# Batch 0's input norm in two halves, x on two queues, K and V of batch 0 in four banks

## The diff under test

The input norm of batch 0 becomes two norms of two tiles each, with their own inverse root on GpSimd. The second half of x is issued from ScalarE's queue. K and V of batch 0 go to four banks, with the queries and the states of batch 0 in other banks than before. V's weights are cast on ScalarE instead of VectorE, ahead of the copy out of the first turned half. The first two tiles are multiplied in the order zH by wH, zL by wH, zH by wL, with the transposes of the other two tiles between the second and the third. GpSimd waits for the front rows of the norm before it makes the low half of K's weights. The 13 and 3 dummy products become 8, 2, 2 and 2, of which two groups wait for the variance and the inverse root.

```diff
 GROUPS = EXPERTS // 4
 W_GROUPS = 6
 GROUP = CHUNKS // W_GROUPS
-NORMS = 4 * BATCHES + 1
-LN_ATT, LN_X1, LN_MOE = (2, 4), (3, 5), (6, 7)
-LN_LAST = (7, 8)
+NORMS = 4 * BATCHES + 2
+LN_IN = (0, 1, 2)
+LN_ATT, LN_X1, LN_MOE = (3, 5), (4, 6), (7,)
+LN_LAST = (8, 9)
 LN_EPS = 1e-5
 QKV = 3 * D_MODEL
 KV_POOL = 2
...
         def a_bank(b, n):
             return psum[:, 4 * b + n, :]
+        def kv_bank(b, t):
+            return a_bank(b, t if b == 0 else t % 2)
+
+        def q_bank(b, m):
+            return a_bank(b, (0, 3)[m] if b == 0 else 2 + m)
+
+        def state_bank(b, m):
+            return a_bank(b, 1 + m if b == 0 else m)
+
         def logits_T(b):
             return y_sb[0:2 * EXPERTS, b].rearrange("p t d -> p (t d)")[:, 0:TOKENS]
...
             return t == TILES - 1 or banks[b][t + 1] != banks[b][t]
         FIRST = 16
-        WARM_START, WARM_Y = 13, 3
+        WARM_START, WARM_STEP = 8, 2
         x_in = [[sem(f"x_in{b}_{n}") for n in range(2)] for b in range(BATCHES)]
         wq_in = sem("wq_in")
...
                     tiles = slice(2 * n, 2 * n + 2)
                     sp.dma_start(x_sb[:, b, tiles], rows[:, tiles]).then_inc(x_in[b][n], 16)
-            load_x(0)
+            sp.dma_start(x_sb[:, 0, 0:2], x0_rows[:, 0:2]).then_inc(x_in[0][0], 16)
             sp.dma_start(w_att[:, :, D_MODEL:2 * D_MODEL], w_qkvo[:, :, D_MODEL:2 * D_MODEL]).then_inc(wk_in, 16)
             sp.dma_start(mats[:, :], c_mats).then_inc(mats_in, 16)
             sp.dma_start(w_att[:, :, 2 * D_MODEL:QKV], w_qkvo[:, :, 2 * D_MODEL:QKV]).then_inc(wv_in, 16)
...
                 if dn is not None:
                     low_dn(dn, 1 - j, s + 1)
-            inverse_root(0)
+            inverse_root(LN_IN[0], slice(0, 2))
+            inverse_root(LN_IN[1], slice(2, TILES))
+            pool.wait_ge(y_front, 2)
             pool.wait_ge(wkH_ready, 1)
             nc.gpsimd.tensor_tensor(wL[:, :, D_MODEL:2 * D_MODEL], w_att[:, :, D_MODEL:2 * D_MODEL],
                                     wH[:, :, D_MODEL:2 * D_MODEL], ALU.subtract).then_inc(wkL_ready, 1)
             pool.wait_ge(wqH_ready, 1)
             nc.gpsimd.tensor_tensor(wL[:, :, 0:D_MODEL], w_att[:, :, 0:D_MODEL], wH[:, :, 0:D_MODEL],
                                     ALU.subtract).then_inc(wqL_ready, 1)
-            inverse_root(1)
+            inverse_root(LN_IN[2])
             low_gu(0, 0, 0)
             low_gu(1, 1, 1)
             inverse_root(LN_ATT[0])
...
             def turn_rows(b):
                 read = (1, 1, 3, 3) if WIDE[b] else (1, 1, 2, 3)
-                turn(y_sb, b, 4 * b, [(o_ready, TILES * b + n + 1) for n in read], oT_psum, WIDE[b])
+                turn(y_sb, b, 4 * b, [(o_ready, TILES * b + n + 1) for n in read], oT_psum, wide=WIDE[b])
             def queries(b, parts=range(KD)):
                 pe.wait_ge(wqL_ready, 1)
+                if b == 0:
+                    pe.wait_ge(kv_biased, 1)
                 for m in parts:
                     r = slice(m * P, (m + 1) * P)
-                    split_product(a_bank(b, 2 + m), [((wH[:, k, r], wL[:, k, r]), (zH[:, b, k, :], zL[:, b, k, :]))
+                    split_product(q_bank(b, m), [((wH[:, k, r], wL[:, k, r]), (zH[:, b, k, :], zL[:, b, k, :]))
                                                      for k in range(KD)]).then_inc(q_psum, 1)
+
+            def turn_first(tiles):
+                turn(y_sb, 0, BANK_TURNED_Y, [(y_front, 1), (y_back, 1), (y_front, 2), (y_back, 2)], yT_psum, tiles, wide=True)
+
+            def first_keys_values():
+
+                r = slice(D_MODEL, QKV)
+                pe.wait_ge(wkH_ready, 1)
+                pe.wait_ge(wvH_ready, 1)
+                pe.wait_ge(yH_ready, 1)
+                for z in (zH, zL):
+                    if z is zL:
+                        pe.wait_ge(yL_ready, 1)
+                    for t in range(2):
+                        for k in range(KD):
+                            product(kv_bank(0, t), z[:, 0, k, t * P:(t + 1) * P], wH[:, k, r], k == 0 and z is zH, False)
+                turn_first(range(2, TILES))
+                pe.wait_ge(wkL_ready, 1)
+                pe.wait_ge(wvL_ready, 1)
+                for t in range(2):
+                    for k in range(KD):
+                        mm = product(kv_bank(0, t), zH[:, 0, k, t * P:(t + 1) * P], wL[:, k, r], False, k == KD - 1)
+                    mm.then_inc(kv_psum, 1)
             def keys_values(b, tiles):
                 r = slice(D_MODEL, QKV)
                 for t in tiles:
-                    if t == 0:
-                        pe.wait_ge(wkL_ready, 1)
-                        pe.wait_ge(wvL_ready, 1)
-                    if t >= 2:
+                    if b == 1 and t >= 2:
                         pe.wait_ge(kv_biased, TILES * b + t - 1)
                     c = slice(t * P, (t + 1) * P)
                     if b == 1:
...
             pe.wait_ge(zeroed, 1)
             warm(WARM_START)
+            pe.wait_ge(ln_var, 1)
+            warm(WARM_STEP)
+            pe.wait_ge(ln_rstd, 1)
+            warm(WARM_STEP)
             pe.wait_ge(mats_in, 16)
-            turn(y_sb, 0, BANK_TURNED_Y, halves(y_front, y_back, 0), yT_psum, wide=True)
-            warm(WARM_Y)
-            keys_values(0, range(TILES))
+            turn_first(range(2))
+            warm(WARM_STEP)
+            first_keys_values()
+            keys_values(0, range(2, TILES))
             queries(0, range(1))
             turn(y_sb, 1, BANK_TURNED_Y, halves(y_front, y_back, 1), yT_psum, wide=True)
             states(0)
...
                                              bias=shift[:, n, t:t + 1]).then_inc(moe_back, 1)
+            act.dma_start(x_sb[:, 0, 2:4], x0_rows[:, 2:4]).then_inc(x_in[0][1], 16)
             act.wait_ge(setup_pool, 1)
             nc.scalar.activation(scratch[:, :], neg_half[:, :], ACT.Relu)
             act.wait_ge(wk_in, 16)
             nc.scalar.copy(wH[:, :, D_MODEL:2 * D_MODEL], w_att[:, :, D_MODEL:2 * D_MODEL]).then_inc(wkH_ready, 1)
-            ln_apply(0, y_sb[:, 0], rows(x_sb, 0), y_back)
-            out_turned(zH, 0, BANK_TURNED_Y, yT_psum, yH_ready, wide=True)
+            ln_apply(LN_IN[0], y_sb[:, 0], rows(x_sb, 0), y_back, range(1, 2))
+            act.wait_ge(wv_in, 16)
+            nc.scalar.copy(wH[:, :, 2 * D_MODEL:QKV], w_att[:, :, 2 * D_MODEL:QKV]).then_inc(wvH_ready, 1)
+            out_turned(zH, 0, BANK_TURNED_Y, yT_psum, yH_ready, wide=True, parts=range(1))
+            ln_apply(LN_IN[1], y_sb[:, 0], rows(x_sb, 0), y_back, range(3, TILES))
+            out_turned(zH, 0, BANK_TURNED_Y, yT_psum, yH_ready, wide=True, parts=range(1, 2))
             act.wait_ge(wq_in, 16)
             nc.scalar.copy(wH[:, :, 0:D_MODEL], w_att[:, :, 0:D_MODEL]).then_inc(wqH_ready, 1)
             act.wait_ge(bq_in, 16)
             act.wait_ge(cols_in, 16)
             keys(0, range(2))
-            ln_apply(1, y_sb[:, 1], rows(x_sb, 1), y_back)
+            ln_apply(LN_IN[2], y_sb[:, 1], rows(x_sb, 1), y_back)
             keys(0, range(2, TILES))
             queries(0, range(1))
             out_turned(zH, 1, BANK_TURNED_Y, yT_psum, yH_ready, wide=True)
...
                 take_stats(n, tiles, range(TILES), ready)
                 variance(n)
-            def ln_apply(n, dst, src, ready):
+            def ln_apply(n, dst, src, ready, which=range(TILES), own_tiles=FRONT):
                 dve.wait_ge(ln_rstd, n + 1)
-                nc.vector.scalar_tensor_tensor(shift[:, n, :], mv[:, n, :, 0], -1.0, rstd[:, n, :],
+                r = slice(which[0], which[-1] + 1)
+                nc.vector.scalar_tensor_tensor(shift[:, n, r], mv[:, n, r, 0], -1.0, rstd[:, n, r],
                                                ALU.mult, ALU.mult).then_inc(shift_ready, 1)
-                for t in FRONT:
+                for t in own_tiles:
                     nc.vector.tensor_scalar(dst[:, t, :], src[t], mv[:, n, t, 0:1], rstd[:, n, t:t + 1],
                                             ALU.subtract, ALU.mult).then_inc(ready, 1)
...
             for b in range(BATCHES):
                 nc.vector.memset(kv[:, b, :, KD:, P:P + 1], 1.0).then_inc(setup_dve, 1)
-            ln_stats(0, rows(x_sb, 0), lambda t: dve.wait_ge(x_in[0][t // 2], 16))
-            ln_apply(0, y_sb[:, 0], rows(x_sb, 0), y_front)
-            dve.wait_ge(wv_in, 16)
+            def x0_here(t):
+                dve.wait_ge(x_in[0][t // 2], 16)
+
+            take_stats(LN_IN[0], rows(x_sb, 0), FRONT, x0_here)
+            variance(LN_IN[0], FRONT)
+            take_stats(LN_IN[1], rows(x_sb, 0), BACK, x0_here)
+            ln_apply(LN_IN[0], y_sb[:, 0], rows(x_sb, 0), y_front, FRONT, range(1))
+            variance(LN_IN[1], BACK)
+            ln_apply(LN_IN[1], y_sb[:, 0], rows(x_sb, 0), y_front, BACK, range(2, 3))
+            low_turned(0, BANK_TURNED_Y, yH_ready, yL_ready, range(1), wide=True)
+            dve.wait_ge(wvH_ready, 1)
             v_cols = slice(2 * D_MODEL, QKV)
```

(45 more changed lines are left out.)

## The program it belongs to

```python
x = x + layernorm(attention(layernorm(x)))      # x: 2 x 512 x 256, f32
x = x + layernorm(moe(layernorm(x)))

# attention, 16 heads of 16, linear in the tokens
Q, K = relu(proj(Wq, bq)), relu(proj(Wk, bk));  V = proj(Wv, bv)
Q, K = Q * decay, K * decay                     # decay = exp(-pos / 512)
KV = einsum('bhnd,bhne->bhde', K, V);  Ksum = K.sum(axis=2)
Z = 1 / (einsum('bhnd,bhd->bhn', Q, Ksum) + 1e-6)
out = (einsum('bhnd,bhde->bhne', Q, KV) * Z) @ Wo.T + bo

# moe: 32 experts, 8 chosen for each token, inner width 96
comb = normalized top-8 softmax weights of x @ gate_w.T, scattered to 32
y = sum_e comb[:, e] * ((silu(x @ gate_proj[e]) * (x @ up_proj[e])) @ down_proj[e])
```

## Where the time went without the edit

| | us |
|---|---|
| median of 3 runs (lowest to highest) | 264.0 (263.04 to 264.29) |
| profiled execution, its own time | 264.43 |
| its span | 262.5 |
| PE busy, share of the span | 249.6, 95% |
| PE weight loads busy | 203.3, 77% |
| VectorE (DVE) busy | 168.6, 64% |
| ScalarE (ACT) busy | 127.9, 49% |
| GpSimd (POOL) busy | 127.5, 49% |
| PE's share of the chain that ended last | 75% |

### Profiler output for the unedited kernel

The page is one execution under the profiler, slowest core; times in us unless marked ns, Lnnn a source line. Parts: engine busy times, 40 slices in busy tenths (PEclk is TensorE's granted clock), DMA queues, the critical chain, the costliest instruction groups (busy, mean ns, idle before and its releaser), DMA issues.

```text
span 262.5 us, 3776 instructions
## 1 busy us (share of the span) xinstructions
PE 249.6 (95%) x1162; PEld 203.3 (77%) x1162; DVE 168.6 (64%) x354; ACT 127.9 (49%) x251; POOL 127.5 (49%) x114
## 2 busy tenths in 40 slices
PE   7799989998899899999999999999999999999991
PEld 2588869886687688888888888888888888888881
DVE  3775898465689866376656657876555665545646
ACT  3453346443554565466355464635545445455432
POOL 2311250231665665633755755566564665665712
PEclk9799999999999999999999999999999999999999
DMA  6999900058000000000000940110000000000002
GB/s 198 343 421 433 423 30 0 2 153 176 1 0 4 0 0 0 2 0 0 0 0 14 224 96 2 35 48 0 0 0 0 0 0 0 0 0 0 0 2 80
DMA packets 7453, 17.64 MB, mean 67 GB/s; under 512 B 1232, under 2 KB 4432, under 8 KB 6672
## 3 DMA queue, kind: packets, MB, share of 16 engines
q1 hardware_dynamic: 7440, 17.48, 20.5%
HBM read 16.29 MB, written 1.18 MB: 67 GB/s over the span
## 4 chain that ended last, share of the span: by engine, by line
PE 75%; DVE 11%; DMA 4%; issue 3%; ACT 2%; POOL 2%; SPq 1%; DVEq 0%; POOLq 0%; ACTq 0%
PE psum L399 43%; PE psum L388 27%; DMA turned<-comb_rows 3%; DVE glu L1068 2%; DVE stats L900 2%; PE psum L414 2%; DVE x_sb L933 2%; DVE glu L1072 1%; POOL rstd L326 1%; SPq L297 1%; DMA x_sb<-in_x 1%; PE psum L572 1%; DMA comb_rows<-combT 1%; ACT glu L752 1%; DVE y_sb L980 1%
## 5 line engine op out<-in xcount | busy, mean ns | idle before, releaser
L331 POOL TENSOR_TENSOR guL<-w_raw,guH 128x512 fp32r<-128x512 f32 x48 | 62.4, 1299 | 89.4 <-ACT guH L721 89.4
L399 PE MATMUL psum<-zH,guH 128*128 128x512 f32 x192 | 75.9, 395 | 1.4 <-POOL guL L331 1.4
L399 PE MATMUL psum<-zH,guL 128*128 128x512 f32 x192 | 74.8, 390 | 0.0
L758 ACT CAST split<-glu 128x512 fp32r<-128x512 f32 x48 | 29.8, 620 | 83.7 <-DVE glu L1072 74.2
L388 PE MATMUL psum<-split 128*128 128x512 f32 x270 | 68.7, 390 | 1.4 <-ACT split L758 1.4
L335 POOL TENSOR_TENSOR split<-w_raw,split 128x256 fp32r<-128x256 f32 x47 | 52.7, 1121 | 15.7 <-ACT split L726 15.7
L388 PEld LDWEIGHTS psum<-split 128*128 128x128 f32 x270 | 50.5, 188 | 12.5 <-POOL split L335 1.8
L399 PE MATMUL psum<-zL,guH 128*128 128x512 f32 x192 | 59.2, 389 | 0.0
L1062 DVE TENSOR_TENSOR split<-glu,split 128x512 fp32r<-128x512 f32 x48 | 33.2, 692 | 27.9 <-ACT split L758 27.7
L399 PEld LDWEIGHTS psum<-zH,guH 128*128 128x128 f32 x192 | 36.0, 188 | 9.9 <-issue 1.9
L399 PEld LDWEIGHTS psum<-zL,guH 128*128 128x128 f32 x192 | 36.0, 188 | 7.6
(11 more groups left out here) (106 smaller groups left out, 197.2 us busy)
## 6 DMA issues: line engine op xcount, KB each, us to landing
w_raw<-in_ffn_w SPq DMA_DIRECT2D x6, 1536.0 KB, 16.5
x_sb<-in_x SPq DMA_DIRECT2D x4, 256.0 KB, 3.9
w_att<-in_w_qkvo SPq DMA_DIRECT2D x4, 256.0 KB, 5.1
turned<-comb_rows SPq DMA_DIRECT2D x8, 128.0 KB, 4.7
turned<-comb_rows SPq DMA_DIRECT2D x4, 256.0 KB, 5.5
kv<-comb_rows SPq DMA_DIRECT2D x8, 128.0 KB, 4.8
kv<-comb_rows SPq DMA_DIRECT2D x4, 256.0 KB, 5.3
out<-att SPq DMA_DIRECT2D x8, 128.0 KB, 1.8
```

The source lines that it names most:

```text
L331: nc.gpsimd.tensor_tensor(guL[:, j, :], w_raw[:, c, 0:GU], guH[:, j, :], ALU.subtract).then_inc(guL_ready, 1)
L399: mm = nc.tensor.matmul(dst, a, right[second], start=start and n == 0, stop=stop and n == last)
L758: nc.scalar.copy(gluH[:, j, :], glu[:, j, :]).then_inc(gluH_ready, 1)
```

## Forecast, written ahead of the run

The prediction took TensorE, busy 95% of the span but not yet fed in the first 17 us, as the bound. K and V ending at 15.0 to 15.8 instead of 17.17 us gave 264.0 - 1.9 = 262.1 us, range 260.8 to 264.2.

## On the chip

Run time stayed within half a per cent, down by 0.45%.

| | before | after |
|---|---|---|
| median of 17 runs, us | 264.0 | 263.02 |
| lowest to highest, us | 262.61 to 265.44 | 262.14 to 263.87 |
| profiled execution, its own time, us | 264.43 | 263.61 |
| its span, us | 262.5 | 261.7 |

The ratio after to before is 0.9955, 95% interval 0.9936 to 0.9975: 1.0 us by the medians, 0.7 to 1.7 us by the interval. The two traces alone show 2.0 us gained in the head (the first 20 us) and 1.1 us lost again at 55 us.

What follows compares the result with a forecast made beforehand.

Steps and rivals of the forecast that it cites:

- GpSimd held up the shift: Before the first transposes: VectorE's 1.22 us shift is held up by GpSimd's 1.26 us subtraction beside it, about 1 us.
- the clock at half rate costs and would be given back: Behind batch 0's norm: four products take 2.27 us instead of 1.08; if dummies keep the clock full, 1.2 us returns.
- The transposes forecast for 6.5 to 7 us: Batch 0's first transposes: estimated to start near 6.5 to 7 us instead of 8.24 us.
- K and V, forecast to end at 15.0 to 15.8 us: Batch 0's K and V: products start near 8.5 us and end at 15.0 to 15.8 instead of 17.17 us.
- the sum: K and V of batch 0: six products per tile about 1.7 us, four tiles 6.8, transposes 0.5, from near 8.5 us.
- an earlier end of K and V passes on without slack: After K and V of batch 0: the chain of waits has no slack, so an earlier start should reach the end.
- the 1.9 us of the forecast: Whole kernel: the likeliest gain, within an expected 1.4 to 2.2 us.
- the early end of the forecast: K and V of batch 0: the earliest forecast end, 15.0 us.
- the last one, 264.0 - 1.9 us: Whole kernel: the likeliest gain of 1.9 us taken off 264.0 us, giving 262.1 us.
- The forecast's strongest way to the other side: In the head: added waits break up PE's work, the clock halves some 3 us, 264.3 us; no separate chance given.

## Looking back

### Why the gain came out at half of the forecast

The main cause: the change takes a bad outcome out of the kernel's first 17 us, and the old kernel has this outcome only in part of its executions. In the bad outcome K's weights land early (their cast starts at 5.73 us), GpSimd's subtraction of 1.26 us on them meets VectorE's shift and holds it (1.22 instead of 0.16 us), TensorE stands idle for 1.87 us, and from about 9.1 us its clock is at half, 1.2 instead of 2.4 GHz, for over 3 us. Against that execution the changed kernel is 2.0 us ahead at 20 us. In another execution of the same head the weights landed at 6.55 us, the subtraction came behind the shift and the clock stayed full. With the router's later weights left out of both kernels, five runs each, the change was worth 0.25 us (261.28 against 261.53 us), and the one head of the old kernel traced there was of this good kind. The measured 1.0 us lies between the two. That the subtraction holds the shift is shown by the experiments told below; that the old kernel's executions are a mixture is argued, from these two traces and from times and mean clocks.

Point by point:

- That GpSimd held up the shift was right. With GpSimd's wait for the norm's rows alone put into the old kernel, the shift took 0.16 us, the transposes started at 7.28 instead of 8.24 us and the kernel took 262.57 us, beside 264.99 us for the old kernel on that chip. A spare GpSimd subtraction that nothing waits for, put at the same place in the old kernel without the router's later weights, brought the long shift back (0.99 us). The one wait does most of what the change does: ScalarE's copy of the second query block came at 20.86 us with it, 20.62 us with the whole change and 22.62 us in the old kernel. What it leaves is a meeting with VectorE's subtraction for V's low half, which took 1.67 us there and 0.69 us in the old kernel, where GpSimd's was over.
- That the clock at half rate costs and would be given back was right in kind. The forecast took 1.2 us for it, from four products at half rate (2.27 against 1.08 us); the half-rate stretch also covers transposes, dummy products of zeros and two more products. From the first transposes to the end of K and V the old kernel took 8.93 us (8.24 to 17.17) with the stretch at half clock and 7.22 us (9.08 to 16.30) at full clock in the trace with the spare subtraction: 1.7 us. Where the transposes came early, not all of this came back: with GpSimd's wait alone the same stretch took 8.13 us (7.28 to 15.41) at full clock, 0.52 us of it idle until V's low half was made. So the costs do not simply add up: the copy of the second query block came at 20.93 us with neither the hold nor the half clock, at 21.76 us with a hold alone and at 22.62 us with both. The changed grouping of the dummy products was not needed for the full clock in the one execution traced with the old dummies and GpSimd's wait, whose clock stayed at 1.00.
- The transposes forecast for 6.5 to 7 us came at 6.92 and 6.61 us in two traces. K and V, forecast to end at 15.0 to 15.8 us, ended at 14.55 us: the sum counted 1.7 us for the six products of a tile, and they take 1.35 us (13.04 to 14.39).
- That an earlier end of K and V passes on without slack was wrong in part. Of 2.6 us there, 2.0 us reached the copy of the second query block, since VectorE's bias and the norm of batch 1 then ended last. That the 2.0 us agree with the 1.9 us of the forecast is in part luck: K and V ended 0.45 us before the early end of the forecast, and 0.6 us was lost behind them.
- The step that failed is the last one, 264.0 - 1.9 us: it took a difference to one traced execution off the median of many that are not all like it. That execution took 264.43 us and was of the bad kind; the old kernel's runs reach from 262.61 to 265.44 us, the new one's from 262.14 to 263.87. The highest time fell by 1.6 us, the lowest by 0.5 us. On another chip (23 runs of the old kernel, 12 of the new) the same two went from 265.90 to 263.23 and from 262.42 to 261.85 us.
- The forecast's strongest way to the other side, a clock that halves again, did not show in the traces: in both of the changed kernel the granted clock is 1.00 in every stretch of the first 20 us. For the executions without a trace it is not ruled out (see below).

The traces also lose 1.1 us at 55 us, where the middle groups of router weights took 7.70 instead of 6.60 us to land. This is no cost of the change that could be shown: the landing took 6.71 us in a second trace of the changed kernel, which ran for 262.83 us, 6.49 us in the old kernel with GpSimd's wait, and 6.29 us in the changed kernel with the last groups held back until the middle ones had landed. It moves from execution to execution. With the later groups left out, five runs of the old kernel lay within 0.2 us and five of the new one within 0.6 us; with the spare subtraction added to the former, twelve runs spread over 2.9 us again, so these transfers are not the only source of spread.

The mean granted clock of single executions gives a hint of how often the outcomes come. The trace with the stretch at half clock has a mean of 0.992, the seven traces without one, of all kernels, have 0.993 to 0.999; the margin is thin, as the mean also falls with the idle time at the end of the kernel. Of 34 further runs of the old kernel 26 have 0.992 or less (10 of 11 on one chip, 16 of 23 on another), with GpSimd's wait alone none of five, without the router's later weights none of ten in both kernels, and with the spare subtraction in the old kernel without them eight of twelve. Of 29 runs of the changed kernel seven have 0.989 to 0.992, so a stretch at half clock may come in it too; none of these was traced.

Three things stay open: in how many executions either kernel has which outcome; why the clock fell to half after 1.87 us of idling in one execution and stayed full after 2.16 us in another; and whether the last groups delay the middle ones, since holding them back gave 262.29 us on a chip where the changed kernel itself was not run.

The Trainium skill bears on the first point: the page "SBUF — State Buffer", section "SBUF: two separate sides", says that VectorE operations with two operands in SBUF and GpSimd operations that read SBUF exclude each other for the whole of an instruction. The traces agree: a shift of 0.16 us ended with the subtraction beside it, at 7.77 and 7.75 us.

On the clock, the page "TensorE: Matmul & The Clock Gate", section "Terms", of the Trainium skill puts the penalty of a throttled stretch at half rate at half its length. An estimate by it from a stretch of about 3.4 us (9.1 to 12.5 us) is 1.7 us, and the traces agree with 1.7 us (8.93 less 7.22).

### What to carry to other kernels

Before a forecast is subtracted from a median, ask whether the trace is a typical execution: compare its own time and clock with those of the runs, and look in its rows for an order of two operations that the landing of a transfer decides. The time alone did not show it here: 264.43 us lies well inside the old kernel's range (262.61 to 265.44). An operation off the critical path (here GpSimd's subtraction for K's low half, which ended at 7.75 us and whose result no product used before 10.26 us) can be held back by one wait, so that it does not meet a short operation on the critical path; look at what it meets then, here the subtraction for V's low half. To see what a change in the head is worth, take out the later wait that blurs the times, in both kernels alike, and check that the head still has the same outcome; here the traced head of the old kernel was bad in the full kernel and good with that wait out.

### What the runs showed of the hardware that was not expected

A 128x4 operation of VectorE that takes 0.16 us alone took 1.22 and 0.99 us beside GpSimd subtractions of 1.26 and 1.04 us. In the changed kernel the meeting is moved, not gone: VectorE's subtraction for V's low half (both operands in SBUF) takes 1.41 us beside GpSimd's, 0.69 us without it, but TensorE needs the result only after the second transposes. Its neighbour with one operand in PSUM (8.35 to 9.03 us) kept its 0.68 us although GpSimd's subtraction began at 8.52 us.

The landing of 256 KB of K's weights, issued at the same time in the old head, came 0.82 us apart in two executions, and with this order of events came about 1.7 us at the copy of the second query block (22.62 against 20.93).
